# Turned second products and a deeper pipeline in the second dense feed-forward of a four-layer transformer kernel

## What was changed

`L1f` turns the experts 1 to 7 (28 of 36 steps); experts 0 and 8 stay plain. In `L1f` alone, first products are issued two steps ahead, and the activations and their two parts have four slots in place of two (a slot holds two chunks, in the same memory). The upper part of chunk 0 is cast by GpSimd, that of chunk 1 by ScalarE right behind its Gelu; VectorE subtracts both lower parts and multiplies the result by the token weights into one of two buffers; the addition into the sums, which VectorE does in `L0f`, is GpSimd's (`sum_step`), three steps behind. Before the transposes of the norm, TensorE also waits until all sums are in X.

```diff
--- before.py
+++ after.py
@@ -93,7 +93,7 @@
 }
 
 
-TURNED = {"L0f": range(1, 7), "L1f": range(0)}
+TURNED = {"L0f": range(1, 7), "L1f": range(1, 8)}
 
 
 PACK = {"L2f": 4 * P + 4 * D + 4 + D, "L3f": 2 * 4 * 112 + 4 * D}
...
@@ -203,7 +204,7 @@
         score_flat = score[:, :, :, :].rearrange("p u h k -> p (u h k)")
         max_rows = score_flat[:, 0:4 * P].rearrange("p (j g c) -> p j g c", j=TG, g=RG)
         w_rec, w_first, w_second, w_att, w_sq, w_ln = (score_flat[:, 512 * i:512 * i + 512] for i in range(1, 7))
-        weighted_y = score_flat[:, H * K + 8 * NT * E:H * K + 8 * NT * E + 512]
+        weighted_y = score_flat[:, H * K + 8 * NT * E:H * K + 8 * NT * E + 1024].rearrange("p (b n) -> p b n", b=2)
         maxima_of = score_flat[:, 7 * 512:7 * 512 + TG * H].rearrange("p (j h) -> p j h", j=TG)
         w_check = sb("w_check", [P, 512])[:, :]
         free = score[:, 1:3, :, :].rearrange("p u h k -> p (u h k)")
@@ -2894,15 +2895,34 @@
                 s_ready = sem("silu", steps * chunks)
             turned = TURNED[tag]
             n_turned = len(turned) * NG
-            h_up_ready = sem("upper_half", n_turned * chunks)
+            h_up_ready = sem("upper_half", n_turned * (1 if tag == "L1f" else chunks))
             h_low_ready = sem("lower_half", n_turned * chunks)
             second_split = sem("weights_upper", len(turned))
             gates_stored = sem("scratch_stored", 16 if n_turned else 0)
             gates_loaded = [sem(f"group_loaded{g}", 16 * len(turned)) for g in range(NG)]
-            sum_ready = sem("o", NG if n_turned else 0)
+            sum_ready = sem("o", NG if n_turned and tag == "L0f" else 0)
             sum_psum = sem("oT_psum", NG if n_turned else 0)
             sum_added = sem("o_used", NG if n_turned else 0)
             y_sums = xn[:, :, :].rearrange("p t d -> p (t d)")
+
+            on_others = tag == "L1f"
+            deep = on_others
+
+            def slot(n):
+                return (n % 4 // 2, n % 2 * chunks) if deep else (n % 2, 0)
+
+            def issued_until(n):
+                return min(n + 2 if deep and n >= NG - 1 else n + 1, steps - 1)
+
+            def hidden_from(n):
+                return range(issued_until(n - 1) + 1 if n else 2 if ahead else 1, issued_until(n) + 1)
+
+            def slot_read(n):
+                return n - 3 if deep else n - 1
+
+            second_low = second_lower_1 if on_others else second_lower
+            h_up_scalar = sem("upper_half_by_scalar", n_turned if on_others else 0)
+            sum_stepped = sem("sums_stepped", n_turned if on_others else 0)
 
             def is_turned(n):
                 return n < steps and n // NG in turned
...
@@ -2972,20 +2992,27 @@
                     if n % NG == 0:
                         pe.wait_ge(second_split.sem, second_split.at(e - turned[0] + 1))
                     pe.wait_ge(y_used.sem, y_used.at(TG * (n - 1)))
-                    pe.wait_ge(h_up_ready.sem, h_up_ready.at(chunks * (at + 1)))
+                    if on_others:
+                        pe.wait_ge(h_up_ready.sem, h_up_ready.at(at + 1))
+                        pe.wait_ge(h_up_scalar.sem, h_up_scalar.at(at + 1))
+                    else:
+                        pe.wait_ge(h_up_ready.sem, h_up_ready.at(chunks * (at + 1)))
                     dst = PS[:, 4 + n % 2, :]
                     for k in range(chunks):
-                        up = h_upper[:, n % 2, k, :]
+                        up = h_upper[:, slot(n)[0], slot(n)[1] + k, :]
                         nc.tensor.matmul(dst, second_upper[:, e % 2, k, :], up, start=k == 0, stop=False)
-                        nc.tensor.matmul(dst, second_lower[:, e, k, :], up, start=False, stop=False)
+                        nc.tensor.matmul(dst, second_low[:, e, k, :], up, start=False, stop=False)
                     pe.wait_ge(h_low_ready.sem, h_low_ready.at(chunks * (at + 1)))
                     for k in range(chunks):
-                        last = nc.tensor.matmul(dst, second_upper[:, e % 2, k, :], h_lower[:, n % 2, k, :],
+                        last = nc.tensor.matmul(dst, second_upper[:, e % 2, k, :], h_lower[:, slot(n)[0], slot(n)[1] + k, :],
                                                 start=False, stop=k == chunks - 1)
                     last.then_inc(y_psum.sem, 1)
 
                 def turn_back(g):
-                    pe.wait_ge(sum_ready.sem, sum_ready.at(g + 1))
+                    if on_others:
+                        pe.wait_ge(sum_stepped.sem, sum_stepped.at(n_turned - 2 * NG + g + 1))
+                    else:
+                        pe.wait_ge(sum_ready.sem, sum_ready.at(g + 1))
                     if g >= 2:
                         pe.wait_ge(sum_added.sem, sum_added.at(g - 1))
                     for j in range(TG):
@@ -3020,8 +3047,8 @@
                     ro["tensor"](pe, 3)
                     pe.wait_ge(upper_ready.sem, upper_ready.at(NG))
                 for n in range(steps):
-                    if n + 1 < steps and not (ahead and n == 0):
-                        hidden(n + 1)
+                    for m in hidden_from(n):
+                        hidden(m)
                     woven = tag == "L0f"
                     if woven and n == steps - 2:
                         if n_turned:
@@ -3039,6 +3066,8 @@
                     if woven and n == steps - 2:
                         after_nm["project_group"](pe, 0)
                     if not woven and n - (steps - NG) >= 2:
+                        if n_turned:
+                            pe.wait_ge(sum_added.sem, sum_added.at(NG))
                         after_nm["transpose_group"](pe, n - (steps - NG) - 2)
                 if not woven:
                     after_nm["tensor_end"](pe)
@@ -3069,11 +3098,14 @@
                             a.wait_ge(h_ready.sem, h_ready.at(i - 1))
                         nc.scalar.activation(gact[0:rows, i % 2, :], PS[0:rows, i % 2, :], c["act"]).then_inc(s_ready.sem, 1)
                     else:
-                        if k == 0 and n >= 2:
-                            a.wait_ge(y_psum.sem, y_psum.at(n - 1))
+                        if k == 0 and slot_read(n) > 0:
+                            a.wait_ge(y_psum.sem, y_psum.at(slot_read(n)))
                         col = (n // NG) * chunks + k
-                        nc.scalar.activation(hT[:, n % 2, k, :], PS[:, i % 4, :], c["act"],
+                        nc.scalar.activation(hT[:, slot(n)[0], slot(n)[1] + k, :], PS[:, i % 4, :], c["act"],
                                              bias=pc(f"{tag}_b1")[:, col:col + 1]).then_inc(h_ready.sem, 1)
+                        if on_others and is_turned(n) and k:
+                            a.wait_ge(h_ready.sem, h_ready.at(i + 1))
+                            nc.scalar.activation(h_upper[:, slot(n)[0], slot(n)[1] + k, :], hT[:, slot(n)[0], slot(n)[1] + k, :], ACT.Copy).then_inc(h_up_scalar.sem, 1)
 
             def vector(v, st):
                 def gate(n, ks=range(chunks)):
@@ -3101,9 +3133,13 @@
                 v.wait_ge(ro["w_ready"].sem, ro["w_ready"].at(1))
                 def lower_hidden(n):
                     for k in range(chunks):
-                        v.wait_ge(h_up_ready.sem, h_up_ready.at(chunks * turned_before(n) + k + 1))
-                        h = hT[:, n % 2, k, :]
-                        nc.vector.tensor_tensor(h_lower[:, n % 2, k, :], h, h_upper[:, n % 2, k, :].bitcast(F32), ALU.subtract).then_inc(h_low_ready.sem, 1)
+                        if on_others:
+                            of_k = h_up_scalar if k else h_up_ready
+                            v.wait_ge(of_k.sem, of_k.at(turned_before(n) + 1))
+                        else:
+                            v.wait_ge(h_up_ready.sem, h_up_ready.at(chunks * turned_before(n) + k + 1))
+                        at, j = slot(n)[0], slot(n)[1] + k
+                        nc.vector.tensor_tensor(h_lower[:, at, j, :], hT[:, at, j, :], h_upper[:, at, j, :].bitcast(F32), ALU.subtract).then_inc(h_low_ready.sem, 1)
 
                 def sum_turned(n):
                     e, g = n // NG, n % NG
@@ -3111,15 +3147,19 @@
                     v.wait_ge(y_psum.sem, y_psum.at(n + 1))
                     v.wait_ge(gates_loaded[g].sem, gates_loaded[g].at(16 * (e - turned[0] + 1)))
                     first = e == turned[0]
-                    if e == turned[-1] and g:
+                    if on_others:
+                        if turned_before(n) - NG >= 2:
+                            v.wait_ge(sum_stepped.sem, sum_stepped.at(turned_before(n) - NG - 1))
+                    elif e == turned[-1] and g:
                         v.wait_ge(sum_ready.sem, sum_ready.at(g))
                     else:
                         v.wait_ge(v_step, st.n)
-                    nc.vector.tensor_tensor(y_sums[:, cols] if first else weighted_y, PS[:, 4 + n % 2, :], qb[:, cols], ALU.mult).then_inc(y_used.sem, TG)
-                    if first:
```

(35 more changed lines are left out.)

## What the kernel has to compute

```python
flat = hidden.reshape(T, d)                    # T = 2048, d = 128
router_probs = jax.nn.softmax(flat @ router_w + router_b, axis=-1)
topk_probs, topk_idx = jax.lax.top_k(router_probs, TOP_K)   # TOP_K = 2
weights = jnp.zeros_like(router_probs).at[jnp.arange(T)[:, None], topk_idx].add(topk_probs)
sh = jax.nn.gelu(flat @ sw1 + sb1, approximate=False)
shared_out = (sh @ sw2 + sb2) / N_SHARED
h1 = jax.nn.gelu(jnp.einsum('td,edh->teh', flat, rw1) + rb1[None], approximate=False)
expert_out = jnp.einsum('teh,ehd->ted', h1, rw2) + rb2[None]
mixed = jnp.einsum('ted,te->td', expert_out, weights)
return (shared_out + mixed).reshape(b, s, d)
```

## Baseline

| what | value |
|---|---|
| median of three runs | 1111.94 us (1110.62 to 1114.56) |
| the profiled execution: its time, its span | 1105.17 us, 1103.4 us |
| busy over the span: TensorE, VectorE, ScalarE, GpSimd | 923.7, 693.1, 517.6, 494.6 us |
| busy in 352 to 475 us (`L1f`): TensorE, VectorE, ScalarE, GpSimd | 120.34, 52.36, 50.09, 26.11 us |
| busy in 160 to 310 us (`L0f`, turned): TensorE, VectorE, ScalarE, GpSimd | 149.50, 125.95, 71.73, 105.11 us |
| granted TensorE clock, 352 to 475 us (share of full speed) | 0.99 |
| one `h_lower` subtraction on VectorE in `L0f`, 128x512 | 982 ns mean |
| one product of PSUM and token weights on VectorE in `L0f`, 128x512 | 678 ns mean |
| last second product of `L1f` starts, runs | 477.73 us, 1.95 us |
| first score product of the next attention (line 1020) | 493.41 us |

### Profiler output for the unedited kernel

One profiled execution on the slowest core, in us unless ns is written; L12 is line 12 of the kernel. 1 busy time (PEld: TensorE's weight loads), 2 busy tenths in 40 slices (PEclk: granted clock), 3 DMA queues, 4 the chain that ended last, 5 costly groups with the idle time before them and its releaser, 6 DMA issues. The chain is left out here.

```text
span 1103.4 us, 18179 instructions
## 1 busy us (share of the span) xinstructions
PE 923.7 (84%) x6440; PEld 731.8 (66%) x6440; DVE 693.1 (63%) x1708; ACT 517.6 (47%) x949; POOL 494.6 (45%) x480
## 2 busy tenths in 40 slices
PE   4888999999988999978898876889377887399992
PEld 3566788887877889954344435889345565299992
DVE  7876558999656443375656744445298776666663
ACT  1666644444436334432443533656245553156662
POOL 4445338788334000530003133646555556756662
PEclk9999999999998999996978985999769998599997
DMA  9999991111000000054526004566200000546643
GB/s 362 166 167 171 171 197 48 49 48 48 1 1 1 1 1 1 24 179 113 134 50 153 12 21 123 182 185 211 92 1 1 1 1 32 167 139 193 188 152 115
DMA packets 84273, 107.67 MB, mean 98 GB/s; under 512 B 7121, under 2 KB 62520, under 8 KB 83792
## 3 DMA queue, kind: packets, MB, share of 16 engines
q1 hardware_dynamic: 78040, 95.97, 37.3%
q0 software_dynamic: 4992, 8.45, 2.2%
q10 hardware_dynamic: 1152, 2.10, 0.5%
HBM read 68.71 MB, written 38.96 MB: 98 GB/s over the span
## 5 line engine op out<-in xcount | busy, mean ns | idle before, releaser
L3075 ACT ACTIVATE hT<-PS,par 128x512 f32<-128x512 f32 x200 | 136.6, 689 | 157.4 <-PE PS L2946 156.0
L1649 POOL TENSOR_TENSOR score<-score,mx 128x1232 f32<-128x1232 f32 x32 | 72.0, 2251 | 92.5 <-DVE mx L1520 92.5
L3154 DVE SCALAR_TENSOR_TENSOR X<-PS,wts,X 128x128 f32<-128x128 f32 x176 | 49.4, 344 | 86.7 <-PE PS L2965 86.6
L3204 POOL CAST h_upper<-hT 128x512 fp32r<-128x512 f32 x96 | 82.4, 893 | 43.2 <-ACT hT L3075 42.5
L3106 DVE TENSOR_TENSOR h_lower<-hT,h_upper 128x512 fp32r<-128x512 f32 x96 | 88.8, 982 | 13.1 <-POOL h_upper L3204 13.1
L2944 PE MATMUL PS<-x_up,w_halves 128*128 128x512 f32 x200 | 85.3, 427 | 0.2 <-ACT hT L3075 0.2
L2625 PE MATMUL PS<-q_up,halves 128*112 128x256 f32 (+1 forms) x276 | 84.2, 305 | 1.2 <-POOL halves L2835 1.0
L1144 DVE TENSOR_REDUCE score<-PS 128x8 f32<-128x616 f32 x64 | 49.8, 795 | 51.7 <-PE PS L1026 46.5
L2626 PE MATMUL PS<-q_up,halves 128*112 128x256 f32 (+1 forms) x276 | 80.4, 291 | 0.0
L2627 PE MATMUL PS<-q_up,halves 128*112 128x256 f32 (+1 forms) x276 | 80.3, 291 | 0.0
L2945 PE MATMUL PS<-x_low,w_halves 128*128 128x512 f32 x200 | 80.1, 401 | 0.0
(11 more groups left out here) (383 smaller groups left out, 2391.9 us busy)
## 6 DMA issues: line engine op xcount, KB each, us to landing
regA<-L3f_w SPq DMA_DIRECT2D x23, 704.0 KB, 4.3
regB<-L2f_w SPq DMA_DIRECT2D x23, 578.0 KB, 4.1
L2f_sorted_x<-empty_row SPq DMA_DIRECT2D x8, 1161.0 KB, 24.6
L3f_sorted_x<-empty_row SPq DMA_DIRECT2D x8, 1161.0 KB, 21.9
qb<-gates_by_expert SPq DMA_DIRECT2D x24, 256.0 KB, 3.1
regA<-L0f_w SPq DMA_DIRECT2D x4, 768.0 KB, 16.2
regA<-L2f_sorted_x SPq DMA_DIRECT2D x23, 129.0 KB, 3.8
regB<-L3f_sorted_x SPq DMA_DIRECT2D x23, 129.0 KB, 4.0
```

The source lines that it names most:

```text
L3075: nc.scalar.activation(hT[:, n % 2, k, :], PS[:, i % 4, :], c["act"], bias=pc(f"{tag}_b1")[:, col:col + 1]).then_inc(h_ready.sem, 1)
L3204: nc.gpsimd.tensor_copy(h_upper[:, n % 2, k, :], hT[:, n % 2, k, :]).then_inc(h_up_ready.sem, 1)
```

## A guess before measuring

The prediction had GpSimd setting the turned steps' pace or nearly so, and its late key work delaying the next attention. Terms: -7 us, +8 us, about 1 us for the clock, giving 1114 us, range 1105 to 1122.

## On the chip

New time over old: 1.0103, so slower.

| | time |
|---|---|
| before, 10 runs | 1104.93 us median (1101.03 to 1114.56) |
| after, 10 runs | 1117.38 us median (1113.12 to 1124.69) |
| ratio after to before | 1.0103, 95% interval 1.0066 to 1.0141 |
| span of the profiled execution, before and after | 1103.4 us, 1119.4 us |

The change made the kernel slower by 1.0%: 12.4 us by the medians, 11.4 by the ratio. The profiled executions lie 16 us apart, which is a little more.

A forecast was written before the change was run, and what follows sets the result against it.

The forecast's parts named there:

- TensorE's own step: Second dense feed-forward: with the second product turned into six matmuls, TensorE alone needs some 2.85 us a step, against 3.18.
- set the pace of the turned steps: Turned steps of the second feed-forward: GpSimd, given casts, additions and weight splits, sets the pace or nearly does.
- the pace would be about 3.05 us a step: Turned steps: GpSimd's work is 2.75 us a step, near 3.05 with waits and some slowing beside VectorE.
- 7 us be gained over the stretch: The 28 turned steps: credited with a gain of 7 us rather than 10, as GpSimd nearly sets the pace.
- 9 to 11 us for TensorE alone: The 28 turned steps: 9 to 11 us would go if TensorE alone counted.
- the tail would start the key work 2 us behind step 31, run 15 us: After the last turned step: GpSimd's key work starts some 2 us late, runs 15; norm's first power about 11 later.
- delays the next attention by 8 us: After the second feed-forward: late key work and VectorE's last sums, statistics and normalisation delay the next attention by 8 us.
- a lower clock: After the pause: a lower clock costs about 1 us.
- The sum: Whole kernel: -7 us gained, 8 us of delay and about 1 us for the clock, giving 1114 us.
- slower by over 0.3%: Whole kernel: outcome slower by over 0.3%, chance 0.40, against 0.37 within 0.3% and 0.23 faster.

## Afterwards

### Why the prediction was right on the side and wrong on two sizes

The main cause of the measured outcome is the late key work on GpSimd. In the kernel before, GpSimd prepares the next attention's keys (15 us) while the dense stage still runs, and is free when the first power of the norm behind the stage is due. With the additions of the turned steps on GpSimd, that work starts only behind the last of them, 2.3 us behind the second product of step 31 (the last turned step); the first power comes 17.3 us behind that product instead of 6.1, and the next attention's first score product 37.9 us instead of 26.7. Holding back nothing but the key work in the kernel before cost 12.5 us by the medians (ratio 1.0110), and in its trace that same way became 9.8 us longer. Turning six experts instead of seven, which frees GpSimd a whole expert earlier, brought the first power back to 6.1 us behind step 31 and the time to that of the kernel before (ratio 0.9995). The second cause is that the turned steps won nothing over the stage to set against this; with GpSimd's additions left out they won 9.7 us, and the kernel took 1106.68 us.

- That turned second products cut TensorE's own step from 3.18 us to about 2.85: right. With GpSimd's additions left out, the step was 2.78 us.
- That GpSimd, not TensorE, would set the pace of the turned steps or nearly so: right in the main. Moving its casts to ScalarE, with everything else kept, took the last eight turned steps from 3.58 us to 2.85 and 2.92. In the kernel after three steps of four took 2.90 us, with VectorE busy throughout; the fourth took 5.60, as the weight splits held up GpSimd's cast and VectorE behind it. What moving the casts took away is that long step.
- That the pace would be about 3.05 us a step: this step failed. The prediction had 2.75 us of GpSimd's work, from a cast of 0.90, an addition of 1.27 and a quarter of 2.2 us of weight splits, and 0.3 us for waits and slowing. Measured in the late turned steps are 0.96 for the cast, 1.59 for the addition, 0.69 for the splits (2.7 us in one burst for four steps) and 0.41 of waiting for VectorE's product (0.2 to 1.2 us at a time), which with a little overlap of neighbouring records is 3.58 us. From step 8 to 32 the kernel took 81.01 us, before 80.95. The 1.27 us came from a subtraction with VectorE hardly at work on the same memory; the stretch it was meant for has VectorE subtracting most of the time. In the kernel before, GpSimd's subtractions of this size beside a busy VectorE (the turned stage of layer 0) took 1.62 us for the first weights and 1.30 for the second.
- That 7 us be gained over the stretch: it was nothing, and the 7 does not follow from the prediction's own figures. At 3.05 us a step against 3.18, 28 steps gain 3.6 us. Its 9 to 11 us for TensorE alone do not follow either: second products of 1.40 to 1.48 us in place of 1.70 gain 6.2 to 8.4 us, and steps of 2.85 gain 9.2. They came near by a shorter step than forecast (9.7 us from step 8 to 32 with the additions left out).
- That the tail would start the key work 2 us behind step 31, run 15 us, and put the first power 11 us later: right to 0.3 us (2.3, 14.8 and 11.2).
- That this delays the next attention by 8 us: mis-sized, it was 11.2. The prediction let 3 us of the 11 disappear without saying where. VectorE and TensorE take up the rest of the dense stage only after the power, and from the first power to the first score product it took 20.55 us before and 20.63 after, so nothing was hidden.
- That a lower clock would cost about 1 us: behind the first score product the kernel after took 610.8 us, before 610.0. The granted clock was 0.86 there and 0.85 before, so that the clock made these 0.8 us is not shown. Around the pause it was lower (0.80 in 460 to 520 us, against 0.87 in 460 to 510 before).
- The sum was +2 us, in the range -7 to +10, and the measured difference is about +12. That 1117.38 us lies inside the stated range is luck: the range was set around the 1111.94 us of the first three runs, and the kernel before ran at 1104.93 us in its ten. The chance given to slower by over 0.3%, 0.40, was the largest of the three; the mechanism deserved more.

The Trainium skill, page "SBUF — State Buffer", section "Who interferes with whom", says that a VectorE instruction with two SBUF inputs contends with a GpSimd instruction that reads SBUF, and that this contention is an exclusive lock. The durations here agree in kind: a subtraction of two SBUF tensors takes 0.65 us with GpSimd idle and 1.31 on average beside the casts and additions, while the product with one input in PSUM stays at 0.68 in both. That the lock holds for the whole of the recorded durations is not what they show: an addition (1.28 us at its shortest), a cast (0.61) and two subtractions (1.30) would need 3.19 us one after another, and the short steps took 2.90.

### What to carry to other kernels

Before an idle engine is given work, look at what stands behind that work in its program order: here 15 us of key preparation and a 1 us power of a norm were pushed behind the last addition. Holding that work back and changing nothing else made the kernel before 12.5 us slower, most of it lost outside the stage that was changed. Take a duration for GpSimd or VectorE from a stretch where the other one is as busy as it will be, add the waits between them, and look for work that comes in a burst: here 2.7 us of weight splits once in four steps made one step of 5.60 us among steps of 2.90. When one late task feeds two consumers, measure both paths before reordering it: taking the powers out of its way moved the loss to a store and reload of the keys.

### What the runs showed of the hardware

What GpSimd and VectorE cost each other depended on which of two operations on SBUF tensors had begun first. GpSimd's addition of two 128x512 float32 tensors took 1.28 us where it began just before VectorE's pair of subtractions (449.02 against 449.09 us), and the pair then took 2.77 us; it took 1.67 where the pair had begun first (438.24 against 438.08), and the pair 2.37. GpSimd's cast of the same size took 0.61 us with VectorE idle and 1.08 beside the subtractions. A subtraction on VectorE took about 0.65 us with GpSimd idle. ScalarE's copy took 0.62 to 0.63 us on average beside all of them, and a product from PSUM and one SBUF operand on VectorE kept its 0.68 us throughout.
